# Experts' results weighed and scattered by pairs of column tiles, reciprocals placed clear of reads of sums, and no large memsets on VectorE in the attentions

## The diff under test

In the experts, TensorE signals each column tile of the results by itself, VectorE weighs a tile when the two tiles of its PSUM bank are there and signals each, and GpSimd scatters each tile when it is weighed; TensorE's wait ahead of overwriting is by pairs as well. In the attentions the trips in which sums are read count as busy when a trip is sought for a reciprocal. The rows of ones in the keys are all set by GpSimd, the setting of `inverse` and `out_sb` to ones gives way to four single columns that only raise the semaphores, and the reciprocals and products on those ones in the first group are left out.

```diff
--- before.py
+++ after.py
@@ -801,15 +801,18 @@
     NEAR = near_before[T]
     ended = [tile_trip[tiles_before[s + 1] - 1] for s in steps]
 
+    reads = {(t + DEPTH) % T for t in ended}
+    busy = [is_near[t] or t in reads for t in range(T)] * 2
+
     def invert_trip(s):
 
         last = ended[s + 2] if s + 2 < QC else T
-        return next((t for t in range(ended[s] + DEPTH + 1, last) if not any((is_near * 2)[t + 1:t + 4])), last)
+        return next((t for t in range(ended[s] + DEPTH + 1, last) if not any(busy[t + 1:t + 4])), last)
 
 
     late = [s for s in steps if invert_trip(s) >= T]
     LATE = len(late)
-    quiet = [t for t in range(DEPTH, T) if not any((is_near * 2)[t + 1:t + 4])]
+    quiet = [t for t in range(DEPTH, T) if not any(busy[t + 1:t + 4])]
     late_trip = [quiet[0], next(t for t in quiet if t >= quiet[0] + 4)][2 - LATE:]
     trip_for = {s: invert_trip(s) for s in steps if s not in late}
     divide_trip = {s: min(t + 3, max(t, ended[s + 2]) if s + 2 < QC else T - 1) for s, t in trip_for.items()}
@@ -842,8 +845,8 @@
         keys_here, queries_here, stored = L["keys_here"], L["queries_here"], L["kept"]
         scores_ready, exp_done, tile_done, out_read, biased, inverted, divided, ones_ready = (
             S.sem(x) for x in ("scores_ready", "exp_done", "tile_done", "out_read", "biased", "inverted", "divided", "ones_ready"))
-        weights, based, ones_set, widened = (S.sem(x) for x in ("weights", "based", "ones_set", "widened"))
-        scratch = S.sb("scratch", [P, 1])
+        weights, based, widened = (S.sem(x) for x in ("weights", "based", "widened"))
+        scratch = S.sb("scratch", [P, 4])
         block = ctx.enter_context(nc.Block())
         per_half = QC // 2
         key_dmas, query_dmas = KEY_LOADS + 1, QUERY_LOADS + 2
@@ -852,7 +855,7 @@
 
             g, s = divmod(n, QC)
             cols = slice(block_of(s) * QW, (block_of(s) + 1) * QW)
-            sp.wait_ge(divided, LATE + n + 1)
+            sp.wait_ge(divided, n + 1)
             store_sums(sp, L, g, s, cols)
 
         @block.sync
@@ -930,8 +933,7 @@
 
                             pe.wait_ge(keys_here[first_of_chunk[bank]], (g + 1) * (16 * key_dmas))
                             if first_of_chunk[bank] != load_order[0]:
-                                pe.wait_ge(ones_ready, load_order.index(first_of_chunk[bank]))
-                                pe.wait_ge(ones_set, load_order.index(first_of_chunk[bank]))
+                                pe.wait_ge(ones_ready, 2 * load_order.index(first_of_chunk[bank]))
                         for k, h, lo, w, at in pieces:
                             at += (bank - first) * QW
                             last = nc.tensor.matmul(scores[t % DEPTH][:, at:at + w],
@@ -971,22 +973,17 @@
         @block.gpsimd
         def _(pool):
             for i, c in enumerate(load_order[1:]):
-                nc.gpsimd.memset(k_split[c][HALF + SHIFT_ROW:HALF + LAST_TERM, :, :].bitcast(F32), 1.0).then_inc(ones_ready, 1)
-                pool.wait_ge(ones_ready, i + 1)
+                for odd in range(2):
+                    nc.gpsimd.memset(k_split[c][odd * HALF + SHIFT_ROW:odd * HALF + LAST_TERM, :, :].bitcast(F32), 1.0).then_inc(ones_ready, 1)
+                    pool.wait_ge(ones_ready, 2 * i + odd + 1)
 
         @block.vector
         def _(dve):
-            for c in load_order[1:]:
-                nc.vector.memset(k_split[c][SHIFT_ROW:LAST_TERM, :, :].bitcast(F32), 1.0).then_inc(ones_set, 1)
-
-            nc.vector.memset(inverse[:, :, :], 1.0).then_inc(widened, 1)
+            nc.vector.memset(scratch[:, 0:1], 1.0).then_inc(widened, 1)
+            nc.vector.memset(scratch[:, 1:2], 1.0).then_inc(out_read, 1)
             for b in range(2):
-
-                nc.vector.memset(out_sb[:, b, :], 1.0).then_inc(stored[b], 16)
-            for b in range(2):
-                dve.wait_ge(stored[b], 16)
+                nc.vector.memset(scratch[:, 2 + b:3 + b], 1.0).then_inc(stored[b], 16)
             dve.wait_ge(widened, 1)
-            nc.vector.tensor_copy(scratch[:, :], inverse[:, 0, 0:1]).then_inc(out_read, 1)
             dve.wait_ge(out_read, 1)
 
             def read_sums(g, s):
@@ -995,18 +992,17 @@
                 dve.wait_ge(tile_done, g * TILES + (tiles_before[s % QC + 1] - (TILES if s < 0 else 0)))
                 nc.vector.tensor_copy(out_sb[:, s % 2, :], sums[:, :]).then_inc(out_read, 1)
                 dve.wait_ge(out_read, g * QC + (s + 2))
-                nc.vector.tensor_copy(scratch[:, :], out_sb[:, s % 2, 0:1])
+                nc.vector.tensor_copy(scratch[:, 0:1], out_sb[:, s % 2, 0:1])
                 nc.vector.stream_shuffle(inverse[:, s % 2, :], out_sb[:, s % 2, :], WIDEN).then_inc(widened, 1)
 
             def invert(g, s, read):
                 dve.wait_ge(widened, g * QC + read)
                 nc.vector.reciprocal(inverse[:, s % 2, :], inverse[:, s % 2, :]).then_inc(inverted, 1)
 
-            def divide(g, s, done):
+            def divide(g, s, done, c):
                 dve.wait_ge(inverted, g * QC + done)
                 nc.vector.tensor_tensor(out_sb[:, s % 2, :], out_sb[:, s % 2, :], inverse[:, s % 2, :], ALU.mult).then_inc(divided, 1)
                 if g == 1:
-                    c = done - 1
                     dve.wait_ge(weights, 48)
                     nc.vector.tensor_tensor(X[:, c * R:(c + 1) * R, :], X[:, c * R:(c + 1) * R, :],
                                             bias[:, :, :].to_broadcast([P, R, 256]), ALU.add).then_inc(based, 1)
@@ -1080,12 +1076,12 @@
                         if trip_for.get(s) == t:
                             invert(g, s, s + 2)
                         if divide_trip.get(s) == t:
-                            divide(g, s, LATE + s + 1)
-                    for i, s in enumerate(late):
+                            divide(g, s, s + 1, LATE + s)
+                    for i, s in enumerate(late if follows else ()):
                         if t == late_trip[i]:
                             invert(g, s, 1)
                         if t == late_divide[i]:
-                            divide(g, s, i + 1)
+                            divide(g, s, i + 1 - LATE, i)
 
             for g in range(GROUPS):
                 group(g, g > 0)
@@ -1093,7 +1089,6 @@
                 if ended[s] + DEPTH >= T:
                     read_sums(GROUPS, s - QC)
             dve.wait_ge(widened, GROUPS * QC + 1)
-            dve.wait_ge(ones_set, len(load_order) - 1)
             dve.wait_ge(based, QC)
     return late
 
@@ -1506,7 +1501,7 @@
         def _(sp):
             for e in range(E):
                 if e >= 2:
-                    sp.wait_ge(y_ready, e - 1)
+                    sp.wait_ge(y_ready, A * (e - 1))
                 for dst, src in ((w1, w1_dram), (w3, w3_dram), (w2, w2_dram)):
                     sp.dma_start(dst[:, e % 2], src[e]).then_inc(w_loaded[e % 2], 16)
 
@@ -1523,10 +1518,10 @@
                     ).then_inc(gathered[e % 2], 16)
 
             def scatter(e):
-                pool.wait_ge(y_done, e + 1)
                 if e >= 1:
                     pool.wait_ge(scattered, 16 * A * e)
                 for a in range(A):
+                    pool.wait_ge(y_done, A * e + a + 1)
                     nc.gpsimd.indirect_dma_start(
                         out=target[:, :], out_offset=bass.IndirectOffsetOnAxis(ap=slot_token[:, e, a:a + 1], axis=0),
                         in_=y[:, e % 2, a, :], in_offset=None, compute_op=ALU.add,
@@ -1575,13 +1570,13 @@
 
             def results(e):
                 pe.wait_ge(h_ready, HT * (e + 1))
-                if e >= 1:
-                    pe.wait_ge(y_done, e)
                 for a in range(A):
+                    if e >= 1:
+                        pe.wait_ge(y_done, A * (e - 1) + (a | 1) + 1)
                     for m in range(HT):
                         last = nc.tensor.matmul(p_y[:, a, :], hid[:, e % 2, m, a * P:(a + 1) * P], w2[:, e % 2, m, :],
                                                 start=(m == 0), stop=(m == HT - 1))
-                last.then_inc(y_ready, 1)
+                    last.then_inc(y_ready, 1)
 
             fill_slots(0)
             for c in range(C2):
@@ -1656,13 +1651,12 @@
 
             def weigh(e):
 
-                dve.wait_ge(y_ready, e + 1)
                 dve.wait_ge(slots_ready, e + 1)
                 if e >= 2:
                     dve.wait_ge(scattered, 16 * A * (e - 1))
                 for a in range(A):
-                    last = V.tensor_scalar(y[:, e % 2, a, :], p_y[:, a, :], slot_weight[:, e, a:a + 1], None, ALU.mult)
-                last.then_inc(y_done, 1)
+                    dve.wait_ge(y_ready, A * e + (a | 1) + 1)
+                    V.tensor_scalar(y[:, e % 2, a, :], p_y[:, a, :], slot_weight[:, e, a:a + 1], None, ALU.mult).then_inc(y_done, 1)
 
             for part in range(HT):
                 make_hot(0, part)
@@ -1673,7 +1667,7 @@
                 for m in range(HT):
```

(2 more changed lines are left out.)

## What the kernel has to compute

```python
x = x + attention_a(layernorm(x))      # softmax(q k / 4) v, 4096 x 4096, 16 heads
x = x + experts(layernorm(x))
x = x + attention_b(layernorm(x))      # causal, bias by distance up to 128
x = x + experts(layernorm(x))

def experts(x):                        # E = 8, capacity 4096 / 8 = 512
    scores = (x @ Wg.T).T
    top_vals, token_idx = top_k(scores, 512)
    token_w = softmax(top_vals, axis=-1)
    xg = x[token_idx]
    h = silu(einsum('eic,ehc->eih', xg, W1)) * einsum('eic,ehc->eih', xg, W3)
    y = einsum('eih,ech->eic', h, W2) * token_w[..., None]
    return zeros_like(x).at[token_idx].add(y)
```

## Where the time went without the edit

| what | value |
|---|---|
| time, median of 3 | 3878.73 us |
| profiled execution, its own time | 3872.6 us |
| its span | 3870.5 us |
| granted TensorE clock, mean | 0.954 |
| TensorE busy | 3480.6 us (90%) |
| ScalarE busy | 2956.4 us (76%) |
| VectorE busy | 2469.9 us (64%) |
| GpSimd busy | 207.8 us (5%) |
| TensorE idle ahead of the sums, until VectorE had read the last ones (L910 after L996) | first layer 6.1 us, second layer 18.6 us |

### One profiled run, no edit

The page is one execution under the profiler, slowest core; times in us unless marked ns, Lnnn a source line. Parts: engine busy times, 40 slices in busy tenths (PEclk is TensorE's granted clock), DMA queues, the critical chain, the costliest instruction groups (busy, mean ns, idle before and its releaser), DMA issues. The chain is left out here.

```text
span 3870.5 us, 58166 instructions
## 1 busy us (share of the span) xinstructions
PE 3480.6 (90%) x22104; PEld 1277.1 (33%) x22104; DVE 2469.9 (64%) x4806; ACT 2956.4 (76%) x3032; POOL 207.8 (5%) x177
## 2 busy tenths in 40 slices
PE   7699999999999999999992997699999989998298
PEld 4222222222232222222241553323322323334154
DVE  7676767767776676777676325566666665665632
ACT  4599999999999999999950114589989989994011
POOL 0000000000000000000000331000000000000043
PEclk9799999999999999999995998899999999999599
DMA  6700003000110003000021336711211212002143
GB/s 228 210 11 8 11 12 67 7 12 12 37 37 12 12 7 66 12 7 9 4 83 45 87 87 217 205 30 32 45 30 33 39 37 59 18 11 91 41 108 70
DMA packets 138767, 207.99 MB, mean 54 GB/s; under 512 B 19184, under 2 KB 85360, under 8 KB 136304
## 3 DMA queue, kind: packets, MB, share of 16 engines
q1 hardware_dynamic: 126192, 187.40, 17.7%
q0 software_dynamic: 12288, 16.79, 2.5%
HBM read 118.91 MB, written 76.55 MB: 50 GB/s over the span
## 5 line engine op out<-in xcount | busy, mean ns | idle before, releaser
L965 ACT ACTIVATE a_probs<-a_scores 128x1024 f32<-128x1024 f32 (+1 forms) x1764 | 1784.3, 1167 | 39.6 <-PE a_scores L937 38.5
L910 PE MATMUL a_sums<-a_probs,a_values 128*32 128x512 f32 x7760 | 1093.5, 606 | 9.5 <-DVE a_out_sb L996 6.1
L965 ACT ACTIVATE b_probs<-b_scores 128x1024 f32<-128x1024 f32 x936 | 953.0, 1177 | 73.6 <-PE b_scores L937 43.5
L937 PE MATMUL a_scores<-a_q_split,a_k_split 50*128 50x512 f32 x4096 | 847.1, 456 | 38.1 <-DMA a_q_split<-shift 25.6
L937 PEld LDWEIGHTS a_scores<-a_q_split,a_k_split 50*128 50x128 f32 x4096 | 381.4, 185 | 963.9 <-ACT a_probs L965 790.4
L910 PE MATMUL b_sums<-b_probs,b_values 128*32 128x512 f32 (+3 forms) x4496 | 578.1, 580 | 19.9 <-DVE b_out_sb L996 18.6
L937 PE MATMUL b_scores<-b_q_split,b_k_split 50*128 50x512 f32 (+3 forms) x2304 | 466.6, 448 | 64.1 <-ACT b_probs L965 39.1
L1049 DVE SCALAR_TENSOR_TENSOR a_powers<-a_powers,a_logs 128x512 f32<-128x512 f32 x648 | 444.7, 686 | 4.1
L937 PEld LDWEIGHTS b_scores<-b_q_split,b_k_split 50*128 50x128 f32 x2304 | 213.5, 187 | 552.7 <-ACT b_probs L965 471.0
L1071 DVE TENSOR_TENSOR b_scores<-b_scores,b_band 128x256 f32<-128x256 f32 (+2 forms) x560 | 180.3, 399 | 262.6 <-PE b_scores L937 262.0
L1031 DVE TENSOR_SCALAR a_logs<-a_scores 128x512 f32<-128x512 f32 x216 | 148.3, 687 | 239.8 <-PE a_scores L937 239.8
(11 more groups left out here) (345 smaller groups left out, 2857.1 us busy)
## 6 DMA issues: line engine op xcount, KB each, us to landing
qk_parts<-a_num SPq DMA_DIRECT2D x64, 256.0 KB, 3.9
qk_parts<-b_num SPq DMA_DIRECT2D x64, 256.0 KB, 3.3
a_k_split<-qk_parts SPq DMA_DIRECT2D x96, 128.0 KB, 4.4
a_w<-in_w SPq DMA_DIRECT2D x24, 512.0 KB, 5.3
b_k_split<-qk_parts SPq DMA_DIRECT2D x96, 128.0 KB, 4.8
b_w<-in_w SPq DMA_DIRECT2D x24, 512.0 KB, 5.2
values<-a_v SPq DMA_DIRECT2D x8, 1024.0 KB, 5.8
a_values<-values SPq DMA_DIRECT2D x16, 512.0 KB, 5.9
```

The costliest lines, as they stand in the source:

```text
L910: last = nc.tensor.matmul(sums[h * 2 * HD:(h + 1) * 2 * HD, lo:lo + w], values[:, k, h * 2 * HD:(h + 1) * 2 * HD], source[:, at:at + w], s ...
L937: last = nc.tensor.matmul(scores[t % DEPTH][:, at:at + w], k_split[k // KEYS][head_rows(h, ROWS), h // 2, k % KEYS * P:(k % KEYS + 1) * P] ...
L965: nc.scalar.activation(probs[t % ring][:, 0:n * QW], scores[t % DEPTH][:, 0:n * QW], ACT.Exp, scale=1 / LOG2E).then_inc(exp_done, 1)
```

## A guess before measuring

The prediction took a PE, VectorE, GpSimd chain to set the program's end, with PE busy between experts. Gains of 9.4 + 1.5 + 0.5 = 11.4 us gave 3867.3 us; it predicted 3867.5 us, range 3860 to 3876.

## Measured

| | before | after |
|---|---|---|
| time, median of 6 runs | 3879.80 us | 3860.24 us |
| lowest and highest | 3874.36 to 3884.56 us | 3852.86 to 3864.06 us |
| span of the profiled execution | 3870.5 us | 3854.7 us |
| granted TensorE clock, mean | 0.954 | 0.956 |

The predicted 3867.5 us was 7 us too high; the measured 3860.24 us lies inside the range, 0.24 us above its lower end, and the sum of 11.4 us holds little more than half of the gain.

A forecast was written before the change was run, and what follows sets the result against it.

The forecast's parts named there:

- the sum of 11.4 us: Whole kernel: 9.4 for the tails, 1.5 for moved reciprocals and 0.5 for dummy reciprocals, giving 3867.3 us.
- The tails: End of each layer's experts: first scatter after half the matmuls and one weighing, 4.7 us sooner, 9.4 us for both layers.
- an allowance of half a microsecond: Program's end: first weighing of a column tile, a quarter of 1.66 us, taken with its start as about 0.5 us.
- Counting the tail twice: Both layers end alike and the second starts only when the first has scattered, so 4.7 us counts as 9.4 us.
- The memsets worth nothing: Attentions: three memsets of 1.77 us in a layer run while first queries are on their way; moving them to GpSimd gains zero.
- The dummy reciprocals: First group of each attention: leaving out reciprocal and product on dummy data frees about 4 us of VectorE, perhaps 0.5 felt.
- The moved reciprocals: Attentions: moving reciprocals wins at most the few microseconds of TensorE idling not due to a store's landing; taken as 1.5 us.
- The feared pile-up of reciprocals: Attentions: reciprocals behind the shortest block's read hold band additions, some 4 us per group, 16 in all, 3885 us; slower 0.06.
- one term set at zero: Attentions: the gain from GpSimd taking over the memsets of 1.77 us, three in a layer, put at zero.
- three terms that were too large: Experts' tails 9.4 us, moved reciprocals in the attentions 1.5 us, dummy reciprocals in the first groups 0.5 us.

## Afterwards

### Why the prediction held, and where its sum was wrong

The measured gain is 19.8 us by the ratio of the runs (14.7 to 24.8; the medians differ by 19.6) and has two main causes of about the same size. The first is that VectorE no longer spends 8.3 us (2472.07 to 2480.38 in the second layer) on setting memory (memsets) at the head of its queue when an attention starts. With the setting of the keys' ones moved behind the third trip, and nothing else changed, the kernel took 3866.8 us against 3879.4, by the ratio 12.8 us less (5.8 to 19.4); with the whole new attention and the old experts it took 3872.0 us, by the ratio 8.9 less (3.9 to 14.4). The second is the earlier scatter at the end of the experts of both layers: with that alone the kernel took 3870.9 us, by the ratio 8.9 less (2.7 to 15.1), and the traces show 4.0 to 4.1 in each layer.

**The tails: right in mechanism, a little large.** The forecast was that the first scatter could start 4.7 us sooner in each layer, since it would wait for half the matmuls and one weighing instead of all. The trace shows 4.0 us at the end of the program (9.15 us from first matmul to first scatter became 5.11) and 4.1 between the first layer's last result matmul and its last scatter. The weighing began 3.86 us after the first matmul where 3.6 was assumed. The scatter began 1.25 us after the start of the weighing, where the sum had an allowance of half a microsecond plus the short gap seen before; it started only 0.37 us after the second tile of the pair was weighed. Why it didn't start behind the first tile alone stays open. Counting the tail twice was right: the stretch from the first layer's last scatter to the second attention's first scores was the same within 1.2 us in all six kernels traced, with the long tail and the short one.

**The memsets worth nothing: wrong, and the step that failed.** The prediction had VectorE's memsets run while the first queries were still on their way, at no cost. TensorE's DMA wait of 19 to 26 us ahead of the first scores is real, but most of it lies ahead of the barrier and not beside the memsets. In the second layer VectorE came through the barrier and began its memsets 1.45 us ahead of the first scores (2472.07 against 2473.52), and the last one ended at 2480.38. Of these 8.3 us the forecast had named only the three that set the ones (5.3 us of busy time); those of the reciprocal's buffer and the output buffer (0.91 us and twice 0.49) stood in the same place. The first band additions stood behind them, ScalarE's first exponential behind those, and TensorE idled 8.30 us. In the first layer the leave to start the sums came late in the same way, and TensorE idled 3.29 us. With the memsets gone from the head of the queue the first exponential of the second layer came 6.2 us sooner and the first sums of the first layer 3.4. The profile of the kernel before had said it: of the 13.0 us of idle time ahead of VectorE's memsets of the ones, 12.2 were ended by the barrier at line 81.

**The dummy reciprocals: forecast small, and nothing seen.** The reciprocals and products on buffers of ones were given 0.5 us of felt time. Without them, and nothing else changed, the kernel took 3879.0 us against 3879.4, a ratio of 0.9997 (0.9985 to 1.0009), and TensorE's wait at the second start was the same (8.31 us against 8.30). In the second layer they lay behind the first band additions (2482.01 against 2480.67), in time that VectorE had to spare: it idled 6.5 us soon after.

**The moved reciprocals: 1.5 us forecast, and none moved.** The new rule counts the trips in which sums are read as busy when it seeks a trip for a reciprocal. VectorE's instructions before and after are the same in the same order but for the starts of the attentions, so the new rule changed no reciprocal's place. It was right that the long wait at the read of block 0's sums belongs to a store and not to a reciprocal: in the second layer VectorE waits 12.0 us for stores after the change and 11.9 before. The feared pile-up of reciprocals behind that read had no ground for the same reason.

So the total was 7 us too high for one term set at zero, worth 9.6 us by the dated starts (3.4 and 6.2) and 8.9 to 12.8 by the two runs, set off in part by three terms that were too large by 1.3, 1.5 and 0.5 us. That 3860.24 us still fell inside the range of 3860 to 3876 is in part luck: it did so by 0.24 us, with about half of the gain from a term that the forecast had at nothing.

**What stays open.** The one trace of the kernel before and the one after differ by 15.8 us, of which the two attentions give 3.5 and 3.1, where their starts alone had saved 3.4 and 6.2. In the second attention the lead was 6.2 us at the first exponential, 3.4 at the eleventh and 3.1 at the end: full clock came 18.2 us after the first scores in both kernels, so that TensorE did at its low clock part of the work for which it now had time. In the other kernels it came out otherwise. From first to last scores the second attention took 1032.4, 1042.3 and 1043.0 us in the three kernels with the late start (the kernel before, the one without the dummy reciprocals, the one with the new experts alone) and 1029.3, 1029.0 and 1033.0 in the three with the early one (the kernel after, the one with the ones set later, the one with the new attention alone). The means differ by 8.8 us, and in the first attention by 3.5; with the 8.1 of the tails that gives 20.4 us, near the measured 19.8. Of the 8.8 us, 6.3 were there at the eleventh exponential. The rest arose at later stretches of low clock, which all six traces have, with lengths that differ: in the 50 us that begin 100 us after the first scores the mean granted clock was 0.93 before, 0.83 in the two others with the late start, and 0.86, 0.93 and 0.93 in those with the early one. Whether the late start has a part in these, or they fell so by chance in single traces, is not settled.

### What to carry to other kernels

Work whose result nobody reads for a long time still costs when it stands at the head of an in-order queue, ahead of the one small thing that the pipeline waits for; give the first permissions and the first operands first, and put the preparations behind them, on the same engine or on an idle one. An engine's row must be dated before it is called hidden: a long DMA wait of one engine covers another's work only where the two lie side by side. Here all but the last 1.45 us of TensorE's 19 us of waiting lay ahead of VectorE's first memset, because the barrier stood between. Where a phase ends in a train of slow issues of fixed pace, signal its pieces one by one: the train's start is what moves. Between experts, where TensorE is busy with the next one anyway, the same signals were worth nothing: from the first to the last result matmul it was 165.3 us with and without them. And a rule in a planner should be checked by the order of the instructions it yields, which here was the old one.

### What the runs showed of the hardware

**A memset costs by the elements of one partition.** VectorE's rows read 1765 ns for the ones in the keys, 2 partitions by 2048, and only 912 ns for `inverse`, 128 partitions by 1024, with 32 times as many numbers; `out_sb`, 128 by 512, reads 485 ns. Those durations grow by 0.83 ns for each element of a partition ((1765 - 912) / 1024), but the memset holds the queue for longer than its row says: the starts of two in a row lie 2.14 us apart at 2048 elements (2472.07 and 2474.21) and 0.54 at 512 (two of 485 ns fill 1.02 us), which is 1.04 ns an element. The three memsets of the ones are 5.3 us of busy time and take 6.3 us of the queue (2472.07 to 2478.40). The Trainium skill (VectorE: DVE Perf Modes, Zero memsets can be issued as uint32) gives one cycle per element for a memset, whatever the type; the linear growth in these rows agrees. GpSimd took 1798 ns for the same 2 by 2048.

**TensorE's full clock comes at different times after the same start.** These are stretches of 5 us, the first of each kernel beginning 10 us after the second attention's first scores, with PEclk as the granted clock (0.50 is 1.2 GHz, 1.00 is 2.4 GHz). The columns are busy time and count of PE, PEld, DVE, ACT and POOL, then PEclk, DMA share and GB/s. The kernel before:

```profile
2483.50:2488.50 5.00, 4.49 (x17) 1.60 (x17) 1.85 (x1) 4.43 (x5) 0.00 (x0) 0.50 1.11 208
2488.50:2493.50 5.00, 5.00 (x30) 1.21 (x31) 1.58 (x3) 4.44 (x5) 0.00 (x0) 0.76 1.05 167
2493.50:2498.50 5.00, 5.00 (x38) 1.57 (x30) 1.90 (x5) 4.60 (x5) 0.00 (x0) 1.00 1.08 270
```

with the dummy reciprocals alone left out, the same late start:

```profile
2480.80:2485.80 5.00, 4.46 (x17) 1.60 (x17) 0.00 (x0) 4.46 (x5) 0.00 (x0) 0.50 1.11 221
2485.80:2490.80 5.00, 5.00 (x24) 1.23 (x21) 0.92 (x2) 4.14 (x4) 0.00 (x0) 0.50 1.07 222
2490.80:2495.80 5.00, 5.00 (x26) 1.36 (x22) 2.01 (x4) 1.94 (x3) 0.00 (x0) 0.51 0.95 214
2495.80:2500.80 5.00, 5.00 (x38) 1.67 (x38) 1.62 (x4) 5.00 (x6) 0.00 (x0) 1.00 0.00 1
```

and with the new attention and the old experts:

```profile
2479.50:2484.50 5.00, 5.00 (x36) 1.49 (x28) 2.78 (x5) 4.19 (x6) 0.00 (x0) 0.89 1.10 213
```

At 1.2 GHz eight matmuls of the sums take 1.93 us and at 2.4 GHz 1.06 us. Counted to the first eight matmuls of the sums that took 1.06 us, full clock was there 12.0, 18.1 and 18.2 us after the second attention's first scores in the three kernels in which VectorE's memsets of the ones don't stand ahead (early start), and 18.2, 24.7 and 24.9 in the three in which they do (late start) and TensorE idled 8.1 to 8.3 us in between. The Trainium skill (TensorE: Matmul & The Clock Gate, What's actually happening) says that the clock is raised by how busy the engine has lately been. These rows lean the same way, with the later rises only where the pause was; but even kernels with the same start differ by 6 us, so that a saving of some microseconds at a start can come out as half or as twice itself in a single trace: the 6.2 us at the second attention's start as 3.1 in the kernel after, and the 3.4 at the first attention's as 6.8 with the ones set later. Such a change is to be judged by the medians and the dated stretches together.
